# Visits of one tiling mode gathered, dense products ahead of the first scores, context keys between the first transpositions: three attention layers on eight cores

## Chip, cores, metric

One Trainium2 chip, eight cores. Each core works on one batch element, with no exchange between cores. The metric is the device time in microseconds of the slowest core. All arithmetic is float32.

## What is computed

Per batch element there are 128 tokens of width 160 (x) and 77 context rows of width 256. The reference, cut to its steps:

```python
# layer 0: cross attention, 20 heads of 8, over the 77 context rows
# (its object, other and IP parts of the keys are empty here)
x = softmax(q k^T / sqrt(8)) v @ wo0 + b0 + x          # q = x wq0; k, v = ctx wk0, ctx wv0
# layer 1: self attention, 20 heads of 64 (INNER = 1280)
n = layer_norm(x, ln1);  x = x + attention(n, n,   a1_wq, a1_wk, a1_wv, a1_wo, a1_bo)
# layer 2: cross attention, 20 heads of 64
n = layer_norm(x, ln2);  x = x + attention(n, ctx, a2_wq, a2_wk, a2_wv, a2_wo, a2_bo)
# feed forward, inner width 640
n = layer_norm(x, ln3);  a, gate = split(n @ w1 + b1)
x = (a * gelu(gate)) @ w2 + b2 + x
```

## The kernel before

The program is written by hand, engine by engine: each of `@block.tensor` (PE), `scalar` (ACT), `vector` (DVE), `gpsimd` (POOL) and `sync` (SP, loads) holds its instructions in the order in which they run, and semaphores tie them. Nothing reorders them, so an instruction that waits holds up everything behind it on its engine. The eight PSUM banks are handed out by a table, `psum_places` (L82): each row of it gives banks to named tiles in the order of use, `free(name)` on PE waits until the tile that had the bank before was drained, and `is_filled`/`is_drained` are the two semaphores of a bank.

The work of PE, in order:

- **Start.** Six products of a tile of zeros (`warm`, L268), then keys and queries of layer 0 (CK, CQ, and the last 32 of the 160 columns apart, CQT and CKT, L430 to L434). The width of 160 is 128 + 32. The 32 rows or columns that are left over ("tails") are products of the array in a smaller tiling: weights of 32 rows by 128 columns, or of 128 rows by 32 columns. The profile writes the shape of the weights behind the tile names, 32\*128 or 128\*32. `scores0` (L272) makes the scores of four heads at once from masked keys: four products on four groups of 32 rows, the fifth on the tail.
- **Layer 0.** Values (CV), three more products of zeros, then `turn` (L297), which transposes the probabilities of four heads with four products; `context_keys` (L360) computes the keys of layer 2, which depend on the context alone, in ten blocks, as filler between the steps; `heads0` (L308) multiplies with the values (128\*32 weights); `residual` (L341) puts x and the bias, a product of one row (1\*128), into the output's bank; then the output product and its 32-row tail (L463, L465).
- **Norm.** DVE's `normalise` takes mean and variance, POOL the root, PE turns the result (`turn_normalised`, L377) into LTT (the tail, four times over the partitions) and LT; `normalised_tail` (DVE) and `normalised` (ACT) write `ntail` and `nT`.
- **Layer 1.** `qk_tails` and `qk_mains` (L403, L407) over `tails` (L384, L393, weights 32\*128, four row groups side by side) and `mains` (L396, L400, weights 128\*128): tiles Q1 g and K1 g hold two blocks of 128 columns each. `scores(1, pair)` (L278, weights 64\*128) needs four of them drained. `self_values` (L411: L417 tails of 320 columns, L420 mains) comes in two halves. Then `turn`, `heads` (L326, weights 128\*64) and `output` (L350) alternate by pair of groups. The exponentials are ACT's (`exps`, L555), the row maxima and reciprocals DVE's, the division by the sum POOL's (`divide`, L834, in place, before `turn`).
- **Layer 2** the same, with `tails`/`mains` of Q2 in five tiles, and `context_values` as filler. **Feed forward**: FG c (gate) and FV c (value), one block per tile, in three rounds of tails and mains; then the bias and five products of `gated` with w2 (L537).

The order of PE around layer 1, as an example:

```python
            qk_tails(0, 1); qk_mains(0); qk_mains(1)
            qk_tails(2, 3); qk_mains(2); scores(1, 0); qk_mains(3)
            qk_tails(4); qk_mains(4); scores(1, 1)
            self_values((0, 1)); scores(1, 2); self_values((2, 3))
            turn(1, 0); turn(1, 1); turn(1, 2); heads(1, 0); turn(1, 3)
            residual(1); heads(1, 1); turn(1, 4)
            output(1, 0); output(1, 1); heads(1, 2); output(1, 2)
```

SP issues nearly all loads, in the order of use: `first_k` in two, `second`, `wk2` in two transfers (columns 0 to 1023 and the rest, L217 and L218, each with a semaphore), tails and main rows of each weight (`load_w1`, in two). ACT issues `first_q`, `first_q_tail`, `x`, `bias` and `vectors` before its first activation.

Of the kernel before, what the change touches and what calls it, by code (L numbers as in the profile page):

```python
# [27 lines left out]
WIDE = 1024  # L28

# [7 lines left out]
WARM_UP, WARM_SCORES, WARM_AFTER_A2 = 6, 3, 10  # L37
# [32 lines left out]
def qk_tail(name, g):  # L70
    return 2 * (g % 2) + (name == "K1"), 256 * (g // 2)


def q2_tail(g):
    return g % 4, 256 * (g // 4)


def ff_tail(name, c):
    return 2 * (c % 2) + (name == "FV"), 128 * (c // 2)


def psum_places():  # L82

    rows = [
        ((3, 4, 5, 7), [("CK",), ("CQ",), ("CQT",), ("CKT",)]),
        ((0, 1, 2, 6, 7), [("S", 0, g) for g in range(GROUPS)]), ((5,), [("CV",)]),
        ((3, 4, 0, 1, 5), [("T", 0, g) for g in range(GROUPS)]), ((2, 6, 3), [("AV", 0, 0), ("RT",), ("OUT", 0)]),
# [4 lines left out]
        ((4, 5, 0, 1, 6), [("T", 1, g) for g in range(GROUPS)]), ((7, 2), [("AV", 1, 0), ("AV", 1, 1)]), ((3, 4), [("OUT", 1), ("AV", 1, 2)]),  # L92
        ((5, 0), [("V2", 2), ("V2", 0)]), ((1, 2), [("LT", 1), ("LTT", 1)]),
        ((4, 6, 7, 5, 3), [("Q2", g) for g in range(GROUPS)]),
        ((0, 1, 2, 4, 6, 7), [("S", 2, n) for n in range(2 * PAIRS)]), ((3,), [("V2", 1)]),
        ((5, 0, 2, 4, 6), [("T", 2, g) for g in range(GROUPS)]), ((1, 3, 5), [("AV", 2, n) for n in range(PAIRS)]), ((7,), [("OUT", 2)]),
        ((0, 2), [("LT", 2), ("LTT", 2)]),
        ((1, 3, 4, 6), [("FG", 0), ("FV", 0), ("FG", 1), ("FV", 1)]), ((5, 0, 2, 7), [("FG", 2), ("FV", 2), ("FG", 3), ("FV", 3)]),
        ((1, 3), [("FG", 4), ("FV", 4)]), ((4,), [("F2",)]),
    ]  # L100
    place, used = {}, {}
    for banks, names in rows:
        for at, name in zip(banks, names):
            place[name] = (at, used.get(at, 0))
            used[at] = used.get(at, 0) + 1
    return place


def two_layers(nc, d, out):
    place = psum_places()  # L110
    ctx = ExitStack()
    with ctx:
# [56 lines left out]
        ld_k0, ld_k1, ld_q, ld_q_tail, ld_second, ld_x, ld_vectors = (sem(f"ld_{n}") for n in ("k0", "k1", "q", "q_tail", "second", "x", "vectors"))  # L169
        ld_wk2, ld_wk2_last, ld_wv2, ld_wv2_last, ld_wo1, ld_wo2, ld_w2 = (sem(f"ld_{n}") for n in ("wk2", "wk2_last", "wv2", "wv2_last", "wo1", "wo2", "w2"))  # L170
        ld_w1 = [sem(f"ld_w1_{j}") for j in range(5)]
        ld_tail = [sem(f"ld_tail_{j}") for j in range(5)]
        zeros_ready, ones_ready, zeroed_v0, zeroed_ctx, zeroed_v2 = (sem(n) for n in ("zeros_ready", "ones_ready", "zeroed_v0", "zeroed_ctx", "zeroed_v2"))
        own_mask_ready = sem("own_mask_ready")
        max_done, recip_done, norm_done = sem("max_done"), sem("recip_done"), sem("norm_done")
        exp_done, summed, spread0, divided0 = (sem(n) for n in ("exp_done", "summed", "spread0", "divided0"))
        stats_done, rstd_done, z_done = sem("stats_done"), sem("rstd_done"), sem("z_done")
        y_done, stored = sem("y_done"), sem("stored")
# [27 lines left out]
        TAIL_LOADS = {WQ1: 2, WK1: 2, WQ2: 4, WFF: 4, WV1: 4}  # L206

        @block.sync
        def _(sp):
# [4 lines left out]
            def load_rows(w, source, loaded, loaded_last):  # L214

                rows = source.rearrange("(c p) n -> p c n", p=128)
                sp.dma_start(w[:, :, 0:WIDE], rows[:, :, 0:WIDE]).then_inc(loaded, 16)  # L217
                sp.dma_start(w[:, :, WIDE:], rows[:, :, WIDE:]).then_inc(loaded_last, 16)  # L218

            def load_w1(j):  # L220
                sp.dma_start(w1[:, j, 0:WIDE], d["w1"][j][:, 0:WIDE]).then_inc(ld_w1[j], 16)
                sp.dma_start(w1[:, j, WIDE:], d["w1"][j][:, WIDE:]).then_inc(ld_w1[j], 16)

            def load_tail(j, to, rows, source):
                sp.dma_start(to[row_group(rows), 0:source.shape[1] * source.shape[2]].rearrange("p (s n) -> p s n", n=source.shape[2]), source).then_inc(ld_tail[j], 16)

            def tail_rows(j):
                return d["tails"][j][0:TAIL, :]

            load_rows(wk2, d["wk2"], ld_wk2, ld_wk2_last)  # L230
            for j, rows in ((WQ1, 0), (WK1, 1)):
                tiles = tail_rows(j).rearrange("p (s n) -> p s n", n=256)
                load_tail(j, tails_qk, rows, tiles[:, 0::2, :])
                load_tail(j, tails_qk, 2 + rows, tiles[:, 1::2, :])
                load_w1(j)
            for n in range(4):
                load_tail(WV1, tails_v, n, tail_rows(WV1).rearrange("p (s n) -> p s n", n=V1N)[:, n:n + 1, :])
            load_w1(WV1)
            sp.dma_start(wo1[:, :, :], d["wo1"].rearrange("(m p) n -> p m n", p=128)).then_inc(ld_wo1, 16)
            load_rows(wv2, d["wv2"], ld_wv2, ld_wv2_last)  # L240
            tiles = tail_rows(WQ2).rearrange("p (s n) -> p s n", n=256)
            for g in range(4):
                load_tail(WQ2, tails_q2, g, tiles[:, g::4, :])
            load_w1(WQ2)
            sp.dma_start(wo2[:, :, :], d["wo2"].rearrange("(m p) n -> p m n", p=128)).then_inc(ld_wo2, 16)
            values, gates = (tail_rows(WFF)[:, FFI * part:FFI * part + FFI].rearrange("p (s n) -> p s n", n=128) for part in range(2))
            for odd in range(2):
                load_tail(WFF, tails_ff, 2 * odd, gates[:, odd::2, :])
                load_tail(WFF, tails_ff, 2 * odd + 1, values[:, odd::2, :])
# [7 lines left out]
        def _(pe):  # L257
# [14 lines left out]
            def scores0(g):  # L272
                dst = bank("S", 0, g)
                free("S", 0, g)
                rows = (q0[row_group(g), :], k0[row_group(g), :]) if g < GROUPS - 1 else (q0_tail[:, :], k0_tail[:, :])
                nc.tensor.matmul(dst[:, 0:4 * CTX], rows[0], rows[1], start=True, stop=True).then_inc(*fills("S", 0, g))  # L276
# [107 lines left out]
            def tails(w, layer, tiles, count, weights, at):  # L384
# [3 lines left out]
                for name in tiles:  # L388
                    free(*name)
# [510 lines left out]
```

## Time and profile before

| | |
|---|---|
| median of 3 runs | 86.57 us (86.22 to 88.42) |
| the profiled execution | 86.39 us |
| its span on the slowest core (4) | 84.6 us |
| spans of the eight cores | 81.7 to 84.6 us |
| busy in that span: PE, weight loads, DVE, ACT, POOL | 76.6, 61.4, 35.0, 34.8, 14.6 us |
| moved by DMA, and read from HBM | 9.89 MB, 9.71 MB |

The span runs from the first to the last instruction of the core; the rest of the execution's time, 1.8 us, lies around it. Every float32 product is two records (two MATMUL, and two LDWEIGHTS on the line PEld); a transposition is one. In the chain of waits a piece is given by its start, its length and the count of records.

### The profile page before, as it was taken

The page shows a single profiled execution, that of the slowest core. Times are in us where ns is not written, and L with a number is a line of the kernel's source. Part 1 is how long each engine was busy: PE and PEld are TensorE (multiplying, and loading weights), DVE is VectorE, ACT ScalarE, POOL GpSimd, SP SyncE. Part 2 cuts the span into 40 slices and gives each one's busy share as a digit, 9 for nine tenths or more (in the row PEclk, how much of TensorE's full clock was granted, in tenths as well). Part 3 has the DMA queues.
Part 4 walks back from the last instruction along what each step waited for, and adds up shares of the span by engine and source line. Part 5 has one row for each costly group of instructions (what it writes and reads, how often), then busy time and mean ns, then how long its engine had stood idle before and what let it go on. Part 6 is the DMA issues. An engine that isn't in the chain of part 4 may idle for free.

```text
span 84.6 us, 1740 instructions; the slowest of 8 cores (81.7 to 84.6 us)
## 1 busy us (share of the span) xinstructions
PE 76.6 (91%) x638; PEld 61.4 (73%) x638; DVE 35.0 (41%) x94; ACT 34.8 (41%) x142; POOL 14.6 (17%) x21
## 2 busy tenths in 40 slices
PE   5989999899999999999499979899986998889980
PEld 5964589778898888666387964698646696878860
DVE  1010595850560437585920307143687030453320
ACT  0502099422034217799043011434896520723500
POOL 7920000000020000444440002000347100010000
PEclk9999999999999999999999999999999999999999
DMA  1989899999999999800000000000000000000001
GB/s 24 232 230 276 263 318 284 282 304 316 352 320 277 260 282 313 262 20 0 0 8 0 0 0 0 0 0 8 0 0 0 0 0 8 0 0 0 0 0 39
DMA packets 8025, 9.89 MB, mean 117 GB/s; under 512 B 785, under 2 KB 6737, under 8 KB 8018
## 3 DMA queue, kind: packets, MB, share of 16 engines
q1 hardware_dynamic: 7536, 9.51, 38.9%
q10 hardware_dynamic: 482, 0.29, 1.5%
q8 instruction: 5, 0.08, 0.4%
q14 instruction: 2, 0.02, 0.1%
HBM read 9.71 MB, written 0.08 MB: 116 GB/s over the span
## 4 chain that ended last, share of the span: by engine, by line
PE 80%; DMA 5%; ACT 4%; DVE 4%; issue 2%; POOL 1%; SPq 0%; DVEq 0%
PE bank L260 29%; PE bank L400 13%; PE bank L337 7%; PE bank L293 6%; PE bank L393 6%; PE bank L305 5%; DMA first_k<-in_first_k 5%; PE bank L420 3%; PE bank L276 3%; ACT probs L561 3%; PE bank L270 3%; PE bank L316 2%; PE bank L537 2%; PE bank L417 2%; DVE probs_t L707 1%
## 5 line engine op out<-in xcount | busy, mean ns | idle before, releaser
L561 ACT ACTIVATE probs<-bank,nmax 128x77 f32<-128x77 f32 (+1 forms) x52 | 16.9, 358 | 6.2 <-DVE nmax L667 6.2
L838 POOL TENSOR_TENSOR probs<-probs,recip 128x512 f32<-128x512 f32 (+1 forms) x10 | 8.7, 871 | 24.7 <-DVE recip L680 24.7
L561 ACT ACTIVATION_READ_ACCUMULATOR probs<-bank,nmax 128x1 f32 x52 | 11.6, 223 | 0.0
L400 PE MATMUL bank<-nT,w 128*128 128x128 f32 x80 | 11.3, 286 | 0.0
L400 PEld LDWEIGHTS bank<-nT,w 128*128 128x128 f32 x80 | 9.6, 191 | 1.1
L305 PE MATMUL bank<-second,probs 128*77 128x128 f32 (+1 forms) x60 | 8.6, 284 | 0.9 <-POOL probs L838 0.9
L667 DVE TENSOR_REDUCE nmax<-bank 128x4 f32<-128x308 f32 (+3 forms) x17 | 7.9, 496 | 3.4 <-PE bank L293 2.3
L305 PEld LDWEIGHTS bank<-second,probs 128*77 128x77 f32 (+1 forms) x60 | 7.1, 152 | 2.6 <-issue 2.4
L592 ACT ACTIVATE oT<-bank 128x512 f32<-128x512 f32 (+1 forms) x6 | 3.2, 526 | 12.4 <-PE bank L337 12.4
L270 PE MATMUL bank<-zeros 128*128 128x128 f32 x38 | 6.8, 348 | 1.1 <-DVE zeros L655 1.1
L842 POOL TENSOR_TENSOR rstd<-ve,half 128x1 f32<-128x1 f32 x3 | 1.7, 552 | 34.5 <-DVE ve L735 34.5
L270 PEld LDWEIGHTS bank<-zeros 128*128 128x128 f32 x38 | 6.4, 258 | 1.1 <-DVE zeros L655 1.1
L260 PE MATMUL bank<-wo,oT 128*128 128x160 f32 x40 | 6.3, 304 | 1.0 <-ACT oT L592 1.0
L260 PEld LDWEIGHTS bank<-wo,oT 128*128 128x128 f32 x40 | 5.5, 190 | 1.4 <-ACT oT L592 1.4
L707 DVE COPY probs_t_ctx<-bank 77x512 f32<-77x512 f32 x7 | 4.7, 673 | 4.4 <-PE bank L305 4.4
L260 PE MATMUL bank<-first_k,wk 128*128 128x96 f32 x40 | 5.6, 282 | 0.3 <-ACT probs L561 0.3
L293 PE MATMUL bank<-k,qT 64*128 64x128 f32 (+1 forms) x80 | 5.7, 283 | 0.0
L260 PEld LDWEIGHTS bank<-first_k,wk 128*128 128x128 f32 x40 | 4.8, 191 | 1.1 <-issue 0.6
L293 PEld LDWEIGHTS bank<-k,qT 64*128 64x128 f32 x80 | 4.9, 187 | 0.9 <-issue 0.4
L260 PE MATMUL bank<-wv,first_k 128*77 128x512 f32 (+1 forms) x12 | 4.7, 526 | 0.0
L707 DVE COPY probs_t<-bank 128x512 f32<-128x512 f32 x4 | 2.7, 682 | 4.3 <-PE bank L305 4.3
L716 DVE COPY k<-bank 128x256 f32<-128x256 f32 x5 | 2.1, 425 | 5.0 <-PE bank L400 5.0
(95 smaller groups left out, 98.6 us busy)
## 6 DMA issues: line engine op xcount, KB each, us to landing
w<-in_w SPq DMA_DIRECT2D x5, 512.0 KB, 8.5
wo<-in_wo SPq DMA_DIRECT2D x2, 800.0 KB, 11.0
wk<-in_wk SPq DMA_DIRECT2D x1, 1024.0 KB, 9.9
wv<-in_wv SPq DMA_DIRECT2D x1, 1024.0 KB, 14.7
w<-in_w SPq DMA_DIRECT2D x5, 128.0 KB, 8.9
w<-in_w SPq DMA_DIRECT2D x1, 400.0 KB, 6.6
second<-in_second SPq DMA_DIRECT2D x1, 384.0 KB, 6.3
first_k<-in_first_k SPq DMA_DIRECT2D x2, 128.0 KB, 3.3
```

The lines of the kernel that those rows point to most:

```text
L260: done = nc.tensor.matmul(dst, lhsT, rhs, start=first and k == 0, stop=last and k == len(terms) - 1)
L270: nc.tensor.matmul(banks[at][:, 0:TOK], zeros[:, :], zeros[:, :], start=True, stop=True)
L293: done = nc.tensor.matmul(bank("S", a, 2 * pair + odd)[:, n * keys:n * keys + keys], qT[rows, m, :], k[rows, m, :], start=True, stop=True)
L305: done = nc.tensor.transpose(dst[0:keys, j * TOK:j * TOK + TOK], probs[:, g, j * keys:j * keys + keys], ident)
L337: done = nc.tensor.matmul(dst[r:r + 64, n * TOK:n * TOK + TOK], v[:, h * HD1:h * HD1 + HD1], probs_t[a][:, g, j * TOK:j * TOK + TOK], star ...
L393: nc.tensor.matmul(bank(*name)[:, m * TOK:m * TOK + TOK], weights[row_group(r), col + m * 128:col + m * 128 + 128], ntail[row_group(r), :] ...
L400: done = nc.tensor.matmul(bank(*name)[:, m * TOK:m * TOK + TOK], w1[:, w, col:col + 128], nT[:, :], start=False, stop=(m == len(cols) - 1))
L561: done = nc.scalar.activation(probs[:, g, c], bank("S", a, tile)[:, j * keys:j * keys + keys], ACT.Exp, bias=nmax[:, a, g, first + j:first ...
L592: nc.scalar.activation(oT[:, blocks[0]:blocks[-1] + 1, :], bank("AV", a, pair)[:, 0:len(blocks) * TOK].rearrange("p (m t) -> p m t", t=TOK ...
L667: done = nc.vector.tensor_reduce(nmax[:, a, g, first:first + n], bank("S", a, tile)[:, 0:n * keys].rearrange("p (j n) -> p j n", n=keys), ...
L707: nc.vector.tensor_copy(probs_t[a][0:keys, g, :], bank("T", a, g)[0:keys, :]).then_inc(*drains("T", a, g))
L838: nc.gpsimd.tensor_tensor(p, p, recip[:, a, g, :].unsqueeze(2).broadcast_to([128, 4, keys]), ALU.mult).then_inc(norm_done, 1)
```

## The change

1. **Start.** `WARM_SCORES` (three products of zeros ahead of the first `turn`) goes; `WARM_KEYS`, two of them, comes between the first query product and the second half of CK. The tails of layer 0 become products of the whole array: `xT_tail`/`wq0_tail`, `bias`, `ones` and `o0_tail` are padded to 128 rows with zeros (memsets on POOL and DVE), CQT and CKT compute columns 32 to 159 in place of the last 32, and the tail heads are read from rows 96 to 127 (`row_group(3)`), beside the other four score products.
2. **Layer 0.** `context_keys` is called 2, 2, 1, 1, 4 blocks at a time, the first two ahead of the first `turn`; `residual(0)` moves behind `turn_reciprocals`. The reciprocals of the sums are taken for 20 values and then copied out to 160.
3. **Layer 1.** Q and K share four-block tiles P 0 to P 5 (`QK_TILES`), all twenty tail products stand in one visit, all four parts of `self_values` in one, all five `turn` in a row, all three `heads` in a row, all outputs in a row.
4. **Layer 2.** Q2 in four tiles of 3, 2, 3 and 2 blocks (`TEN_TILES`), all ten tails and all ten mains together, the three `scores` together; `output(2, 0)` and `turn(2, 4)` ahead of `heads(2, 1)`, which is followed by `heads(2, 2)`.
5. **Feed forward.** The same `ten_tails` and `ten_mains`, the gates first.
6. **Loads.** `wk2`, `wv2` and each `w1` in one transfer; `x` and `vectors` move from ACT's queue to SP's, behind `wk2`; `first_q_tail` and `bias` are issued after the memset of their tiles.
7. PSUM places, and the order on ACT and DVE, follow.

```diff
-WARM_UP, WARM_SCORES, WARM_AFTER_A2 = 6, 3, 10
+WARM_UP, WARM_KEYS, WARM_AFTER_A2 = 6, 2, 10
+QK_TILES = (("Q", 0, 4, 0, 0), ("K", 0, 4, 1, 0), ("Q", 4, 4, 2, 0), ("K", 4, 4, 3, 0), ("Q", 8, 2, 0, 512), ("K", 8, 2, 1, 512))
+TEN_TILES = ((0, 3), (3, 2), (5, 3), (8, 2))
...
+            sp.dma_start(wk2[:, :, :], d["wk2"].rearrange("(c p) n -> p c n", p=128)).then_inc(ld_wk2, 16)
+            sp.dma_start(x_in[:, :], d["x"]).then_inc(ld_x, 16)
+            sp.dma_start(vectors[:, :], d["vectors"]).then_inc(ld_vectors, 16)
...
             products(queries0, [(wq0[:, 0:MAIN], xT)], True, False)
+            warm(WARM_KEYS, 0)
             pe.wait_ge(ld_k1, 16)
...
-            products(queries0, [(wq0_tail[0:TAIL, 0:MAIN], xT_tail[0:TAIL, :])], False, True).then_inc(*fills("CQ"))
-            products(bank("CQT")[0:TAIL, 0:TOK], [(wq0[:, MAIN:DIM], xT), (wq0_tail[0:TAIL, MAIN:DIM], xT_tail[0:TAIL, :])]).then_inc(*fills("CQT"))
-            products(bank("CKT")[0:TAIL, 0:CTXP], [(wk0[:, c, MAIN:DIM], ctxT[:, c, :]) for c in range(2)]).then_inc(*fills("CKT"))
+            products(queries0, [(wq0_tail[:, 0:MAIN], xT_tail)], False, True).then_inc(*fills("CQ"))
+            products(bank("CQT")[:, 0:TOK], [(w[:, TAIL:DIM], t) for w, t in ((wq0, xT), (wq0_tail, xT_tail))]).then_inc(*fills("CQT"))
+            products(bank("CKT")[:, 0:CTXP], [(wk0[:, c, TAIL:DIM], ctxT[:, c, :]) for c in range(2)]).then_inc(*fills("CKT"))
...
-            pe.wait_ge(*is_drained("CQ"))
-            warm(WARM_SCORES, place[("CQ",)][0])
+            context_keys(range(0, 2))
             turn(0, 0)
             turn(0, 1)
+            context_keys(range(2, 4))
             turn(0, 2)
-            context_keys(range(0, 2))
+            context_keys(range(4, 5))
             turn(0, 3)
...
             scores(1, 1)
-            self_values((0, 1))
             scores(1, 2)
-            self_values((2, 3))
-            turn(1, 0)
-            turn(1, 1)
-            turn(1, 2)
-            heads(1, 0)
-            turn(1, 3)
+            self_values(range(4))
+            for g in range(GROUPS):
+                turn(1, g)
             residual(1)
-            heads(1, 1)
-            turn(1, 4)
-            output(1, 0)
-            output(1, 1)
-            heads(1, 2)
-            output(1, 2)
+            for pair in range(PAIRS):
+                heads(1, pair)
+            for pair in range(PAIRS):
+                output(1, pair)
...
-            act.dma_start(x_in[:, :], d["x"]).then_inc(ld_x, 16)
-            act.dma_start(bias[:, :], d["bias"].unsqueeze(0)).then_inc(ld_x, 16)
-            act.dma_start(vectors[:, :], d["vectors"]).then_inc(ld_vectors, 16)
+            act.wait_ge(zeroed_bias, 1)
+            act.dma_start(bias[0:1, :], d["bias"].unsqueeze(0)).then_inc(ld_bias, 16)
```

The order on PE, first at the start of layer 0, from the scores on (wk is the weight of the context keys, probs the probabilities that are transposed, x128 the columns written). Before:

```order
L276 MATMUL bank<-k_tail,q_tail 128x308
L260 MATMUL bank<-second,first_k 77x160 x2
L270 MATMUL bank<-zeros 128x128 x3
L305 MATMUL bank<-second,probs 77x128 x12
L260 MATMUL bank<-first_k,wk 128x96 x4
L305 MATMUL bank<-second,probs 77x128 x8
```

Now:

```order
L262 MATMUL bank<-k_tail,q_tail 128x308
L245 MATMUL bank<-second,first_k 77x160 x2
L245 MATMUL bank<-first_k,wk 128x96 x4
L292 MATMUL bank<-second,probs 77x128 x8
L245 MATMUL bank<-first_k,wk 128x96 x4
L292 MATMUL bank<-second,probs 77x128 x4
L245 MATMUL bank<-first_k,wk 128x96 x2
L292 MATMUL bank<-second,probs 77x128 x4
```

The first product with wk now stands ahead of every transposition, behind the values alone.

Second, PE in layer 1 from the tails of Q and K to the values. Before:

```order
L393 MATMUL bank<-ntail,tails_qk 128x128 x8
L400 MATMUL bank<-nT,w 128x128 x8
L393 MATMUL bank<-ntail,tails_qk 128x128 x8
L400 MATMUL bank<-nT,w 128x128 x4
L293 MATMUL bank<-k,qT 128x128 x8
L400 MATMUL bank<-nT,w 128x128 x4
L393 MATMUL bank<-ntail,tails_qk 128x128 x4
L400 MATMUL bank<-nT,w 128x128 x4
L293 MATMUL bank<-k,qT 128x128 x8
L417 MATMUL bank<-tails_v,ntail 128x320 x2
L420 MATMUL bank<-w,nT 128x320 x2
L293 MATMUL bank<-k,qT 128x128 x4
```

Now:

```order
L386 MATMUL bank<-ntail,tails_qk 128x128 x20
L374 MATMUL bank<-nT,w 128x128 x12
L280 MATMUL bank<-k,qT 128x128 x8
L374 MATMUL bank<-nT,w 128x128 x8
L280 MATMUL bank<-k,qT 128x128 x12
L424 MATMUL bank<-tails_v,ntail 128x320 x4
L427 MATMUL bank<-w,nT 128x320 x4
```

The counts of each kind are the same; fourteen pieces (with one more pair of L417 and L420 behind those shown) became seven.

Third, PE in layer 1 behind that, through the attention's output. Before:

```order
L305 MATMUL bank<-second,probs 128x128 x12
L337 MATMUL bank<-probs_t,v 64x128 x8
L305 MATMUL bank<-second,probs 128x128 x4
L260 MATMUL bank<-xb,second 128x160
L260 MATMUL bank<-bias,ones 128x160
L337 MATMUL bank<-probs_t,v 64x128 x8
L305 MATMUL bank<-second,probs 128x128 x4
L260 MATMUL bank<-wo,oT 128x160 x8
L337 MATMUL bank<-probs_t,v 64x128 x4
L260 MATMUL bank<-wo,oT 128x160 x2
```

Now:

```order
L292 MATMUL bank<-second,probs 128x128 x20
L245 MATMUL bank<-xb,second 128x160
L245 MATMUL bank<-bias,ones 128x160
L324 MATMUL bank<-probs_t,v 64x128 x20
L245 MATMUL bank<-wo,oT 128x160 x10
```

All five transpositions now stand ahead of the first product with v.

## Rows read from the trace of the kernel before

**Rows 1.** The page: busy time, share and instructions; and the chain by engine

```profile
PE 76.6 (91%) x638; PEld 61.4 (73%) x638; DVE 35.0 (41%) x94; ACT 34.8 (41%) x142; POOL 14.6 (17%) x21
...
PE 80%; DMA 5%; ACT 4%; DVE 4%; issue 2%; POOL 1%; SPq 0%; DVEq 0%
```

**Rows 2.** Chain of waits, core 4, layer 1: start us, us, what, records

```profile
25.85 0.66 PE bank L393 x16
26.50 1.98 PE bank L400 x16
...
29.14 1.09 PE bank L400 x8
30.23 1.09 PE bank L293 x16
...
32.41 0.64 PE bank L393 x8
...
35.24 0.74 PE bank L417 x4
35.97 1.28 PE bank L420 x4
```

**Rows 3.** Timeline, core 4: weight loads of context keys behind a 32-row product

```profile
22.35 1.86 PEld L260 LDWEIGHTS bank<-first_k,wk 128*128 128x128 f32 x16 [0.17 <-issue]
```

**Rows 4.** Spans and mean granted TensorE clock: the slowest core

```profile
core 4: 84.6 us, clock 1.000
```

**Rows 5.** Timeline of PE, core 4: zeros, first tails of layer 1

```profile
11.99 1.49 PE L270 MATMUL bank<-zeros 128*128 128x128 f32 x6
...
25.78 0.73 PE L393 MATMUL bank<-ntail,tails_qk 32*128 32x128 f32 x16
```

**Rows 6.** The same of core 1, with the values' wait for their load

```profile
8.56 0.74 PE L260 MATMUL bank<-second,first_k 128*77 128x160 f32 x4 [0.87 <-DMA second<-in_second]
9.13 0.83 PE L270 MATMUL bank<-zeros 128*128 128x128 f32 x6
...
22.88 0.73 PE L393 MATMUL bank<-ntail,tails_qk 32*128 32x128 f32 x16
```

**Rows 7.** Line L218, core 2: issue of the last part of wk2, its landing

```profile
L218 SPq DMA_DIRECT2D wk<-in_wk x1: 469/469/469, 2.6 to 2.6; - x1
...
DMA to landing us min/median/max: 11.6/11.6/11.6
```

**Rows 8.** Chain of waits, core 4, layer 0

```profile
15.37 1.13 PE bank L260 x8
16.50 0.87 PE bank L305 x8
```

**Rows 9.** Timeline, core 4, layer 1: a maximum, two exponentials, a division, a copy

```profile
31.35 0.69 DVE L667 TENSOR_REDUCE nmax<-bank 128x4 f32<-128x512 f32 x1 [0.66 <-PE bank L293]
...
37.38 0.38 ACT L561 ACTIVATE probs<-bank,nmax 128x128 f32<-128x128 f32 x1
...
38.75 0.40 ACT L561 ACTIVATE probs<-bank,nmax 128x128 f32<-128x128 f32 x1
38.84 1.04 POOL L838 TENSOR_TENSOR probs<-probs,recip 128x512 f32<-128x512 f32 x1 [1.08 <-DVE recip L680]
...
41.45 0.68 DVE L707 COPY probs_t<-bank 128x512 f32<-128x512 f32 x1
```

**Rows 10.** Timeline, core 4: statistics of an output (L731), later tails (L393), the end

```profile
50.63 0.33 DVE L731 BATCH_NORM_STATS2 stats<-bank 128x6 f32<-128x160 f32 x1 [3.37 <-PE bank L260]
...
53.90 0.73 PE L393 MATMUL bank<-ntail,tails_q 32*128 32x128 f32 x16 [0.28 <-DVE ntail L748]
...
73.02 0.33 DVE L731 BATCH_NORM_STATS2 stats<-bank 128x6 f32<-128x160 f32 x1 [3.37 <-PE bank L260]
...
75.95 0.50 PE L393 MATMUL bank<-ntail,tails_ff 32*128 32x128 f32 x8 [0.28 <-DVE ntail L748]
...
82.18 0.33 DVE L825 TENSOR_TENSOR y<-bank,xb 128x160 f32<-128x160 f32 x1 [1.49 <-PE bank L537]
```

More of the change, by code:

```diff
@@ L224, in load_tail @@
[L224 to L234, printed above, removed]
+                sp.dma_start(w1[:, j, :], d["w1"][j]).then_inc(ld_w1[j], 16)
@@ L244, in _ @@
+            for r, (first, count) in enumerate(TEN_TILES):
+                load_tail(WQ2, tails_q2, r, 0, 128 * first, 128 * count)
             load_w1(WQ2)
             sp.dma_start(wo2[:, :, :], d["wo2"].rearrange("(m p) n -> p m n", p=128)).then_inc(ld_wo2, 16)
[L246 to L249, printed above, removed]
+            for r, (first, count) in enumerate(TEN_TILES):
+                load_tail(WFF, tails_ff, r, 0, 128 * ((first + FB) % MB), 128 * count)
@@ L386, in tails, with qk_mains, ten_tails @@
+            def qk_mains(n):
+                kind, first, count, _, _ = QK_TILES[n]
+                w = WQ1 if kind == "Q" else WK1
+                pe.wait_ge(*is_drained("LT", 0))
+                pe.wait_ge(ld_w1[w], 16)
+                for m in range(count):
+                    done = mains(w, bank("P", n), m, 128 * (first + m), m == count - 1)
+                done.then_inc(*fills("P", n))
+            def ten_tails(w, layer, name, weights):
                 pe.wait_ge(*is_drained("LTT", layer))
@@ L403, in qk_tails @@
-            def qk_tails(*groups):
-                pe.wait_ge(ld_tail[WQ1], 16 * TAIL_LOADS[WQ1])
-                tails(WK1, 0, [(name, g) for g in groups for name in ("Q1", "K1")], 2, tails_qk, qk_tail)
-            def qk_mains(g):
-                for w, name in ((WQ1, "Q1"), (WK1, "K1")):
-                    mains(w, 0, (name, g), (256 * g, 256 * g + 128))
+                for n in range(len(TEN_TILES)):
+                    free(name, n)
+                for m in range(3):
+                    for n, (first, count) in enumerate(TEN_TILES):
+                        if m < count:
+                            nc.tensor.matmul(bank(name, n)[:, m * TOK:m * TOK + TOK], weights[row_group(n), m * 128:m * 128 + 128], ntail[row_group(n), :],
+                                             start=(m == 0), stop=False)
@@ L411, in self_values, with ten_mains @@
+            def ten_mains(w, layer, name, n, shift):
+                pe.wait_ge(*is_drained("LT", layer))
+                pe.wait_ge(ld_w1[w], 16)
+                first, count = TEN_TILES[n]
+                for m in range(count):
+                    done = mains(w, bank(name, n), m, 128 * ((first + m + shift) % MB), m == count - 1)
+                done.then_inc(*fills(name, n))
             def self_values(parts):
@@ L814, in _ @@
             reciprocals(2, 4)
[L815 to L816 removed]
+            turned(2, 3)
             normalise(2)
```

292 lines of the change are left out of this document (141 added, 151 removed), and 4 rows, old and new, of the table rows.

## The prediction

> **What bounds the kernel now.** I began with the page: PE is busy for 91% of the span and holds 80% of the chain that ended last [rows 1]. So the time is a sum of PE's pieces, and the chain, read in order of time, gives each piece its price. In layer 1, eight products of L400 took 1.98 us and four took 1.09 us [rows 2]: 0.89 for four more is 0.22 a product, and 1.09 - 0.89 leaves 0.20 that belongs to no product. Every piece in that stretch carries it, and each stands between products whose weights have another shape. The weight loads say what it is: 0.17 us in which the first load behind a 32-row product doesn't start, though nothing but PE itself is awaited [rows 3]. A change of tiling costs 0.2 us, whatever it is made for.
>
> The start was read next, core by core, since cores differ there. The six records of zeros took 1.49 us on core 4 and 0.83 on core 1 [rows 5, 6]; that is the array at 1.2 and at 2.4 GHz, although the printed clock is 1.000 [rows 4]. Core 4, the slowest, reaches the first tails of layer 1 at 25.78 us, core 1 at 22.88. Then I looked for what the new order would make PE wait for: the landing of `wk2`. On core 2 its last part was issued at 2.6 and took 11.6 us [rows 7], so it landed at 14.2; that was the latest of the eight.
>
> **The change, part by part.** From the two orders I count changes of tiling: start 6, now 2; layer 0 7, now 4; projections of layer 1 14, now 7; its attention 7, now 2; projection and scores of layer 2 7, now 4; its attention 7, now 4; feed forward 8, now 2. That is 56 and 25; 31 times 0.2 would be 6.2 us. What is really paid has to be worked out by stage, as new waits stand in some.
>
> *Start to the tails of layer 1.* PE's products up to the values get denser (fewer changes, no 32-row tails but full products, two more of zeros). None of this sets the end, because the first context keys now stand ahead of all transpositions and need all of `wk2`. PE is through with the values at about 9.5 to 12 us, by the clock (core 1 began them at 8.56 for a load [rows 6], core 4 ended three products of zeros behind them at 13.48 [rows 5]). The whole of `wk2` lands at 14.2 on core 2; `x`, 80 KB, no longer travels ahead of it. Bounds: the first part's landing on that core, about 13.1, and 14.2; I take 13.9, near the row. From the first context key to the tails took 10.41 us before (15.37 to 25.78 [rows 8, 5]). Now twelve more transpositions stand in that stretch, 0.11 each by eight in 0.87 [rows 8], so +1.3; three changes fewer, -0.6; and the last four key products no longer cover the wait for `ntail`, about 0.9 from LTT to the tails as in layer 2, against LT's own 0.45, so +0.4. That makes 11.5, and the tails start at 13.9 + 11.5 = 25.4 against 25.78: **-0.4**. The shorter reciprocal, the padded bias and ACT's waits for memsets are covered: all are done before the keys. With the bounds: -1.2 to -0.1.
>
> The gap in front of `wk2` is also a matter of the clock. Core 1 had 0.87 us without work there and its zeros behind it ran at 0.83 us for six records, at full speed [rows 6]; by that row the sum stays. The Trainium skill speaks against the change here: "TensorE: Matmul & The Clock Gate", section "HAM oscillation", says that PE waiting for loads between bursts of products goes back to half clock, and that each new burst then starts slow. By that rule the sum would end 1.6 us higher, with the price of the first rival.
>
> *Projections of layer 1, to the end of the first scores.* Before: 25.85 to 31.32 [rows 2]. Now: twenty tails in six rounds. A round of four products side by side costs as much as a round of two (eight in two rounds 0.66, four in two rounds 0.64 [rows 2]), so 0.2 + 6 x 0.22 = 1.5. Twelve mains 0.2 + 12 x 0.22 = 2.9, scores 1.09. Sum 5.5 against 5.47: **0**.
>
> *From there to the output of layer 1.* I call the end of the first scores 0. Eight mains 1.98. DVE now has two maxima of 0.69 ahead of the copy of P 3, 0.68 [rows 9], done at 2.15, so PE waits 0.2. Two scores in one visit, 1.09 + 0.44, to 3.7. V tails, four side by side, one round for the old two, 0.74; V mains 0.2 + 4 x 0.53 = 2.3 (two took 1.28), to 6.8. ACT's five groups of exponentials take 1.37 each (37.38 to 38.75 [rows 9]) plus 0.1 or 0.2 and end at 8.5, and the last division (1.04 on POOL) at 10.1. Hence PE, free at 6.8, has all five transpositions done only at 10.6, with some 1.5 us of waiting inside: **this is what is late next**. Residual 0.54, heads 0.2 + 20 x 0.11 = 2.4, output 0.2 + 10 x 0.27 = 2.9: the output is full at 16.5. Before it was at 50.6 - 31.3 = 19.3 [rows 10]. **-2.8**. If the waits that the old order hid came on top (1.5 us), -1.3; if PE had none, -4.3.
>
> *Norm and fillers* between output and tails: unchanged in layer 1 (50.63 to 53.90) and layer 2 (73.02 to 75.95 [rows 10]). **0**.
>
> *Layer 2, tails to output.* Before 53.90 to 73.0, 19.1. PE's projection and scores save three changes and one round, 0.8, but the first scores come 0.6 later, since all ten mains stand ahead of them; so ACT's exponentials end 0.3 later, and the third transposition waits for POOL as before. After it one visit of `heads` fewer, and two changes less: I get 18.1. **-1.0**, between 0 (exponentials decide) and -1.4 (all changes paid).
>
> *Feed forward.* Before 75.95 to 82.18, 6.2 us. Now tails 0.93 in three rounds, mains 0.2 + 10 x 0.22 = 2.4, bias 0.27 without a change, five products at 0.27, held by DVE's products with the gate, 0.4 each: 5.2. **-1.0**.
>
> *Sum.* -0.4 + 0 - 2.8 - 1.0 - 1.0 = -5.2. From the profiled execution, 86.39, that gives 81.2. The median is 0.2 above that execution, hence **81.4 us**.
>
> **Rivals.**
>
> *The clock falls in the new gap.* PE used to work through the landing of `wk2`; now it stands idle from about 9.5 to 13.5 us on cores whose clock rose early, and more of them will have, since the start is denser. If one core then drops to 1.2 GHz, the first products behind the wait run at half speed. Bounds from rows: 0, and the difference between cores 4 and 1, 2.9 us, for the whole slow spell that core 4 had. I take 1.6: the time is 83.0. For it: one core of eight is enough, as the slowest counts. Against: core 1 had gaps of up to 0.9 us there and kept its clock, though none was so long. The Trainium skill's page on the clock gate, section "HAM oscillation", has it so; no row here shows a fall.
>
> *The saved changes turn into waits.* If the exponentials and divisions bound both attentions, the gains of layers 1 and 2 (3.8) are given back in part or whole, and 85.2 is the end. For it: ACT and POOL already ended waits of PE there. Against: together they are busy for far less than PE [rows 1].
>
> *The load is early.* `wk2` lands at 12.5 on all cores: the tails start at 24.0, and the time is 80.0.
>
> *Slower.* PE's long idle stretches, the start's and those ahead of the fourth and fifth transposition in both attentions, each cost the clock for as long as core 4's slow spell: 3 x 2.9 = 8.7 on top of 81.4 is 90.1. It decides from the second such spell on (2 x 2.9 is over 5.2). Against: core 1 kept full speed over its wait [rows 6], and the waits in the attentions are split into pieces by transpositions.
>
> *The change doesn't do what it says*, that is, a change of tiling costs nothing when the pieces are longer, as the 0.2 is drain that overlaps: then only the V tails' round and the layer 2 round go, 0.8 us, and it ends at 85.6. The constant 0.20 for pieces of four and of eight products speaks against it.
>
> **Chances.** Forecast 0.56; clock falls in the gap 0.24; early load 0.08; saved changes become waits 0.07; nothing saved 0.03; slower 0.02. The first three are faster than 84.8, that is by over 2%, about what a measurement of this kernel can tell from no change, and with some of the waits' case that is 0.92; within 2% 0.06; slower 0.02. The range reaches down to the early load, 79.8, and up past the fallen clock to 83.6. Left out are the cases in which the waits or nothing saved decide, and the slower one.
>
> **What would show it.** Right: the chain has seven pieces between the tails and the values of layer 1; PE has one wait of some microseconds at the first product with `wk2`, ended by a DMA; tails of layer 1 near 25 us on the slowest core; waits of PE on POOL at the third to fifth transposition of layer 1, together about 1.5 us; the records of the first keys behind the gap 0.12 us apart (twice that: the clock fell). Wrong: PE waiting for `wk2` beyond 14.5 us, or maxima that come late enough to hold the transpositions past 11 us behind the first scores, or pieces whose length per product has grown.

## Result: 84.0 us, faster by 3%, above the forecast's range

| | before | changed |
|---|---|---|
| median (range) | 86.8 us (86.2 to 88.4) | 84.0 us (83.4 to 85.1) |
| the profiled execution | 86.39 us | 85.11 us |
| span of the slowest core in it | 84.6 us (core 4) | 83.3 us (core 1) |

The ratio is 0.970, with a 95% interval of 0.963 to 0.976. The forecast was 81.4 us, with 83.6 as the end of its range. Here and below, runs in which a whole die was held at a lower clock are left out of medians and ranges, and a ratio compares only runs within 1.5% of the fastest of their kernel, so that the profiled execution of 85.1 us is not in the ratio above.

The page of the changed kernel, its busy line, its chain by engine, the granted clock in 40 slices, and the groups and the load that concern `wk2`:

```profile
PE 71.2 (85%) x636; PEld 61.4 (74%) x636; DVE 32.6 (39%) x92; ACT 34.2 (41%) x141; POOL 15.4 (18%) x23
...
PEclk9999998555999999999999999999999999999999
...
PE 64%; DMA 15%; DVE 6%; POOL 5%; ACT 4%; issue 3%; SPq 1%; DVEq 0%
...
L245 PE MATMUL bank<-first_k,wk 128*128 128x96 f32 x40 | 7.2, 339 | 4.4 <-DMA wk<-in_wk 4.4
...
wk<-in_wk SPq DMA_DIRECT2D x1, 1280.0 KB, 12.2
```

Against [rows 1] PE's part of the chain fell from 80 to 64% and DMA's rose from 5 to 15%: the end of `wk2`'s load now lies on the path. The three slices with a 5 behind it are the loss. The mean clock by core says on how many cores that happened; not one of the eight has 1.000, as core 4 had before [rows 4]. Two of them:

```profile
core 1: 83.3 us, clock 0.959
...
core 4: 81.4 us, clock 0.958
```

PE's timeline on core 1, with the wait in front of a group in brackets:

```profile
9.25 0.74 PE L245 MATMUL bank<-second,first_k 128*77 128x160 f32 x4
14.40 1.99 PE L245 MATMUL bank<-first_k,wk 128*128 128x96 f32 x8 [4.42 <-DMA wk<-in_wk]
16.19 1.91 PE L292 MATMUL bank<-second,probs 128*77 128x128 f32 x8
17.89 1.86 PE L245 MATMUL bank<-first_k,wk 128*128 128x96 f32 x8
```

The same core by stretches of 1 us (busy shares of PE, PEld, DVE, ACT and POOL, then the granted clock, DMA share, GB/s):

```profile
12.00:13.00 1.00, 0.00 (x0) 0.00 (x0) 0.00 (x0) 1.00 (x7) 0.00 (x0) 1.00 0.98 316
13.00:14.00 1.00, 0.00 (x0) 0.00 (x0) 0.00 (x0) 0.60 (x4) 0.00 (x0) 0.93 1.00 319
14.00:15.00 1.00, 0.60 (x3) 0.63 (x4) 0.00 (x0) 0.00 (x0) 0.00 (x0) 0.50 0.98 292
...
19.00:20.00 1.00, 1.00 (x7) 1.00 (x7) 0.00 (x0) 0.00 (x0) 0.00 (x0) 0.50 0.94 294
20.00:21.00 1.00, 1.00 (x8) 1.00 (x8) 0.29 (x1) 0.00 (x0) 0.00 (x0) 0.66 1.04 327
21.00:22.00 1.00, 1.00 (x16) 0.84 (x16) 0.87 (x3) 0.34 (x1) 0.00 (x0) 1.00 0.93 304
```

PE stands idle for 4.42 us. At the end of it the clock goes from 1.00 to 0.50, that is from 2.4 to 1.2 GHz, and PE, busy all the time from 14.4 on, has it back only in the slice from 20. The eight records of the first keys take 1.99 us, against 1.13 on core 4 before [rows 8].

Behind the tails of layer 1 the clock is whole. Core 4's chain of waits (start, length, what, records) and DVE's statistics of the two outputs, to be held against [rows 2 and 10]:

```profile
27.43 1.61 PE bank L386 x40
...
33.06 1.98 PE bank L374 x16
...
39.62 3.07 POOL probs L834 x3
...
42.83 0.63 PE bank L292 x4
...
52.55 0.94 PE bank L406 x20
...
73.91 0.94 PE bank L406 x20
...
79.01 0.33 DVE y L819
```

```profile
49.28 0.33 DVE L727 BATCH_NORM_STATS2 stats<-bank 128x6 f32<-128x160 f32 x1 [6.12 <-PE bank L245]
...
70.98 0.33 DVE L727 BATCH_NORM_STATS2 stats<-bank 128x6 f32<-128x160 f32 x1 [5.00 <-PE bank L245]
```

| step, core 4 | before | forecast | measured |
|---|---|---|---|
| start to tails of layer 1 | 25.78 | 25.4 | 27.43 (core 1: 29.37) |
| to the end of the first scores | 5.47 | 5.5 | 5.63 |
| to the statistics of layer 1 | 19.3 | 16.5 | 16.22 |
| norm, to the tails of layer 2 | 3.27 | 3.27 | 3.27 |
| to the statistics of layer 2 | 19.12 | 18.1 | 18.43 |
| norm and zeros, to the tails of FF | 2.93 | 2.93 | 2.93 |
| FF, to y | 6.23 | 5.2 | 5.10 |

From the tails on the forecast said -4.8 us, and it is 56.40 - 51.58 = -4.82. Only the first line missed: on the slowest core it is +3.6 in place of -0.4. 3.6 - 4.8 = -1.2, which is the difference of the two profiled executions, -1.28.

### The profile page after: what moved, and what is told of

It is laid out like the page before. It is cut to its first block, busy times and chain, and to the rows that moved or that the text cites. A ratio compares the mean times of both kernels' runs of the same rounds, so it can differ in the third digit from the quotient of the medians.

```text
span 83.3 us, 1707 instructions; the slowest of 8 cores (79.6 to 83.3 us)
## 1 busy us (share of the span) xinstructions
PE 71.2 (85%) x636; PEld 61.4 (74%) x636; DVE 32.6 (39%) x92; ACT 34.2 (41%) x141; POOL 15.4 (18%) x23
## 4 chain that ended last, share of the span: by engine, by line
PE 64%; DMA 15%; DVE 6%; POOL 5%; ACT 4%; issue 3%; SPq 1%; DVEq 0%
PE bank L245 22%; DMA wk<-in_wk 15%; PE bank L374 12%; PE bank L292 7%; PE bank L324 5%; PE bank L280 5%; POOL probs L834 5%; ACT probs L553 3%; PE bank L255 3%; PE bank L303 2%; PE bank L406 2%; PE bank L386 2%; PE bank L529 2%; PE bank L427 2%; DVE ntail L744 2%
## 5 line engine op out<-in xcount | busy, mean ns | idle before, releaser
L553 ACT ACTIVATION_READ_ACCUMULATOR probs<-bank,nmax 128x1 f32 x52 | 12.2, 235 | 0.0
L292 PE MATMUL bank<-second,probs 128*77 128x128 f32 (+1 forms) x60 | 10.2, 307 | 2.2 <-POOL probs L834 2.2
L292 PEld LDWEIGHTS bank<-second,probs 128*77 128x77 f32 (+1 forms) x60 | 7.8, 166 | 4.4 <-issue 4.0
L245 PE MATMUL bank<-first_k,wk 128*128 128x96 f32 x40 | 7.2, 339 | 4.4 <-DMA wk<-in_wk 4.4
L245 PEld LDWEIGHTS bank<-first_k,wk 128*128 128x128 f32 x40 | 6.8, 256 | 4.9 <-issue 4.9
L374 PE MATMUL bank<-nT,w 128*128 128x128 f32 x80 | 10.0, 280 | 0.0
L703 DVE COPY probs_t_ctx<-bank 77x512 f32<-77x512 f32 x6 | 4.1, 676 | 10.2 <-PE bank L292 10.2
L568 ACT ACTIVATE probs_t_ctx<-bank 77x512 f32<-77x512 f32 x4 | 2.4, 605 | 9.5 <-PE bank L292 9.5
L727 DVE BATCH_NORM_STATS2 stats<-bank 128x6 f32<-128x160 f32 x3 | 1.0, 332 | 11.8 <-PE bank L245 11.8
L572 ACT ACTIVATE qT<-bank 128x512 f32<-128x512 f32 (+1 forms) x3 | 1.6, 526 | 5.9 <-PE bank L374 5.9
## 6 DMA issues: line engine op xcount, KB each, us to landing
w<-in_w SPq DMA_DIRECT2D x5, 640.0 KB, 10.6
wo<-in_wo SPq DMA_DIRECT2D x2, 800.0 KB, 13.6
wk<-in_wk SPq DMA_DIRECT2D x1, 1280.0 KB, 12.2
```

The costliest lines, as they stand in the source:

```text
L245: done = nc.tensor.matmul(dst, lhsT, rhs, start=first and k == 0, stop=last and k == len(terms) - 1)
L292: done = nc.tensor.transpose(dst[0:keys, j * TOK:j * TOK + TOK], probs[:, g, j * keys:j * keys + keys], ident)
L374: return nc.tensor.matmul(dst[:, n * TOK:n * TOK + TOK], w1[:, w, col:col + 128], nT[:, :], start=False, stop=last)
L553: done = nc.scalar.activation(probs[:, g, c], bank("S", a, tile)[:, j * keys:j * keys + keys], ACT.Exp, bias=nmax[:, a, g, first + j:first ...
L568: nc.scalar.activation(probs_t[a][0:keys, g, :], bank("T", a, g)[0:keys, :], ACT.Copy).then_inc(*drains("T", a, g))
L703: nc.vector.tensor_copy(probs_t[a][0:keys, g, :], bank("T", a, g)[0:keys, :]).then_inc(*drains("T", a, g))
```

## Experiments

Eleven kernels, in three sets. The theory: PE's wait for the single load of `wk2` lets the clock fall, and the slow products behind it are the loss. Its main rival: the load itself lands too late, and the clock is a small part.

**Zeros in the wait.** Both run the changed kernel with products of zeros between the values and the first keys; nothing waits for them.

```diff
             products(bank("CV")[0:CTX, 0:DIM], [(ctxT[:, c, 0:CTX], wv0[:, c, :]) for c in range(2)]).then_inc(*fills("CV"))
+            warm(12, place[("CQ",)][0])      # z6: 6
             context_keys(range(0, 2))
```

z12: 

> Edit: twelve products of zeros behind the values of layer 0, ahead of the first context key; nothing else. Theory A (the wait for wk2 leaves PE idle for 2.4 to 4.4 us, and that idleness takes TensorE to 1.2 GHz for the next 3 to 7 us): PE is idle for less than 2 us there, the granted clock stays 1.00 on all or nearly all cores, the first tails of layer 1 start some 11.6 us after the first key on every core, and the time is about 81.5 us. Theory B (the late landing of wk2 alone costs the time, the clock's spell is hidden under it): 84.0 us, as in the changed kernel.

z6: 

> Edit: six products of zeros in the same place, a half dose: PE idle for some 1 to 3 us. Theory A: the clock falls on fewer cores than in the changed kernel, time between 82 and 84 us. Theory B: 84.0 us.

z12 ran in 82.6 us (81.6 to 83.5; ratio 0.960, 0.948 to 0.972), z6 in 83.0 (82.8 to 84.6). These times alone don't decide between theory and rival: z12's interval overlaps the changed kernel's (0.963 to 0.976), it was measured in another set of runs, and 82.6 lies between the two expectations. The trace does. PE's timeline of z12, core 5:

```profile
8.96 2.84 PE L255 MATMUL bank<-zeros 128*128 128x128 f32 x24
12.74 1.10 PE L245 MATMUL bank<-first_k,wk 128*128 128x96 f32 x8 [0.93 <-DMA wk<-in_wk]
13.68 1.04 PE L292 MATMUL bank<-second,probs 128*77 128x128 f32 x8
```

The load lands when it landed, and still the keys take 1.10 us and no core's clock falls in the start. All eight reach the tails at 24.3 to 25.7 us. From the first key to the tails it is 11.94 us on every core, where the changed kernel needs 13.6 to 15.0. So the fall costs 1.65 to 3.1 us. In the profiled run of z6 two cores fell and six did not. One that did not, and one that did:

```profile
core 0 of [0, 1, 2, 3, 4, 5, 6, 7], span 80.4 us
...
14.48 1.10 PE L245 MATMUL bank<-first_k,wk 128*128 128x96 f32 x8 [3.43 <-DMA wk<-in_wk]
...
core 4 of [0, 1, 2, 3, 4, 5, 6, 7], span 81.0 us
...
13.36 1.10 PE L245 MATMUL bank<-first_k,wk 128*128 128x96 f32 x8 [3.08 <-DMA wk<-in_wk]
14.30 1.38 PE L292 MATMUL bank<-second,probs 128*77 128x128 f32 x8
15.47 1.86 PE L245 MATMUL bank<-first_k,wk 128*128 128x96 f32 x8
```

Core 4 fell only after its first keys, in the transpositions; core 0, with the longer wait, did not fall, and ended 0.6 us ahead of it though its load came 1.1 us later. In each of the six runs of z6 two to five cores have a mean clock below 0.98. Even so its time, 83.0, can't be told from z12's.

**The load in five parts** (parts5), each with its semaphore, so that the first keys wait for 256 KB:

```diff
-            sp.dma_start(wk2[:, :, :], d["wk2"].rearrange("(c p) n -> p c n", p=128)).then_inc(ld_wk2, 16)
+            for part in range(5):
+                cols = slice(256 * part, 256 * part + 256)
+                sp.dma_start(wk2[:, :, cols], d["wk2"].rearrange("(c p) n -> p c n", p=128)[:, :, cols]).then_inc(ld_wk2[part], 16)
...
-                    pe.wait_ge(ld_wk2, 16)
+                    pe.wait_ge(ld_wk2[m // 2], 16)
```

> Edit: wk2 is loaded in five transfers of 256 columns (two blocks) each with its own semaphore, each pair of context keys waits for its own part. Theory A: the first keys start near 9.5 us, PE is never idle for 2 us, the clock stays at 1.00, the tails of layer 1 start near 23 us, time about 79.5 us. Theory B: the first part comes earlier, 82.5 us, whatever the clock does. A third: the last parts land as late as before (about 12.5 to 14 us) and PE then waits for them with smaller gaps, clock kept, 80.5 us.

Measured: 79.6 us (77.7 to 81.4). PE on core 0:

```profile
7.70 0.77 PE L248 MATMUL bank<-second,first_k 128*77 128x160 f32 x4
8.60 1.10 PE L248 MATMUL bank<-first_k,wk 128*128 128x96 f32 x8
```

No wait, no fall, and the tails begin at 20.8 us here and by 23.9 on the last core. The start is now bound by ACT's exponentials: on core 0 the chain of waits lies on ACT from 7.6 to 12.3 us, but for 0.3 us. The median is 4.4 us below the changed kernel's, more than the zeros gave, since the wait itself went too.

**Two parts, and five parts without the change.** halves is the changed kernel with the two transfers of before; b_parts is the kernel before with the five.

halves: 

> The changed kernel with wk2 in the two transfers of the kernel before (1024 columns, then 256, each with its semaphore). If the start failed only because the whole weight was put into one wait, this gives most of it back: the first part lands about 1.1 us before the last, PE waits 1.1 us less, fewer cores fall, 82 to 83 us. If the placing of the key products ahead of the transpositions is what counts, the first part still lands behind 12.5 us, PE waits 1.3 to 3.3 us, some cores fall, and the slowest core decides: 83 to 84.

b_parts: 

> The kernel before with wk2 in five parts and nothing else. Before, PE came to the first keys at 12.5 to 15.4 us, when the load had about landed, so the five parts should give at most what the cores with the early clock waited there, 0.5 to 1 us on one or two cores, and nothing on the slowest: 86 to 87, within 1% of the kernel before. If the five parts by themselves were worth the 4 us that they brought in the changed kernel, it would be 83.

halves: 83.0 us (83.0 to 83.3); b_parts: 86.9 (86.2 to 87.2), ratio 1.002 (0.997 to 1.006), no difference. In halves cores 2 and 6 waited 3.28 and 3.67 us and had a mean clock of 0.958; four others had 0.978, two kept theirs. So merging the two loads cost about 1 us (by the medians of two sets of runs). The other 3.4 us that parts5 gains come from parts small enough for keys that stand so early; moving four of the key blocks back behind three transpositions, next, gains only 0.8. And the parts alone are worth nothing where PE comes to the keys at 12.8 to 16.1 us, when the weight is there: in the changed kernel they are worth 4.4.

**The keys behind three transpositions** (keys_behind):

```diff
-            context_keys(range(0, 2))
             turn(0, 0)
             turn(0, 1)
-            context_keys(range(2, 4))
             turn(0, 2)
+            context_keys(range(0, 4))
```

> Edit: the first four blocks of context keys stand behind the first three turns of layer 0 instead of ahead of and between them. PE is no longer held in front of the turns by wk2, but has little to do before wk2 lands. Theory A: PE is still idle for most of the time from 9.5 us to the landing, in two or three shorter pieces, so the clock falls on some or all cores and the time is 82.5 to 83.5 us. Theory B (what costs is that the turns are held): 82.0 us.

83.2 us (82.7 to 83.5). In the profiled run six of eight cores kept the clock and ended at 77.0 to 77.7, below every core of z12, since the transpositions no longer wait for the load. The other two, 80.3 and 81.4 us, set the time. Core 2:

```profile
11.05 0.63 PE L292 MATMUL bank<-second,probs 128*77 128x128 f32 x4 [0.64 <-ACT probs L552]
14.05 4.07 PE L245 MATMUL bank<-first_k,wk 128*128 128x96 f32 x20 [2.36 <-DMA wk<-in_wk]
```

The 20 records took 2.44 us on core 5 and 4.07 here.

**What made PE so early?** The kernel before with padded tails in layer 0 (b_pad), and with two products of zeros behind the first query product (b_zeros):

```diff
+            warm(2, 0)                                      # b_zeros
-            products(queries0, [(wq0_tail[0:TAIL, 0:MAIN], xT_tail[0:TAIL, :])], False, True)
+            products(queries0, [(wq0_tail[:, 0:MAIN], xT_tail)], False, True)   # b_pad; CQT, CKT alike
```

b_pad: 

> Base: the kernel before. Edit: only the padded tails of layer 0's queries and keys (full products in place of 32-row and 32-column ones, fifth score product beside the other four). Theory A (a start without 32-row and 32-column products is what brings TensorE to 2.4 GHz near 6 us): most or all cores run the scores (L276) in 0.80 us for the eight records in place of 1.41, scores end about 2 us earlier, and where PE then has nothing to do before the first exponentials the clock may fall again; time 84.5 to 86.5. Theory B (the two products of zeros behind the first query are what brings it): scores at 1.41 us on most cores, as before, time 86 to 87.

b_zeros: 

> Base: the kernel before. Edit: only the two products of zeros between the first query product and the second half of CK. Theory A: the clock is as late as before on most cores, time 86 to 87.5. Theory B: most cores run the eight score records in 0.80 us, time 84.5 to 86.5.

b_pad 87.4 us (two runs, 85.4 and 89.4), b_zeros 87.1 (85.1 to 87.8), before 87.2 beside them. Each alone brings the high clock before the scores on most cores of its profiled run (six and seven of eight, where the kernel before had two and b_parts three), so the two can't be ranked. Neither makes the kernel faster beyond doubt: PE then waits at the first keys, 0.84 us for ACT or 0.9 to 1.7 for `wk2`, and in b_pad core 4 fell and ended last, at 87.6:

```profile
13.77 1.99 PE L261 MATMUL bank<-first_k,wk 128*128 128x96 f32 x8 [1.54 <-DMA wk<-in_wk]
```

Its clock stood at 0.50 until 23 us, and from the first key to the tails it took 15.0 us, where the other seven cores took 10.4. This is the changed kernel's fault, without the change and behind a shorter wait, and it cost 4.6 us, more than any core of the changed kernel lost.

**What is a saved change of tiling worth?** tails_apart is parts5 with the tails of P 4 and P 5 in a visit of their own ahead of `qk_mains(4)`; l1_old is parts5 with PE's old order of turns, heads and outputs in layer 1, and ACT and DVE as changed.

tails_apart: 

> Base: the changed kernel with wk2 in five transfers (parts5). Edit: the tail products of P 4 and P 5 stand in a visit of their own, between the mains of P 3 and P 4, two changes of tiling more, the same products. If a change costs 0.2 us: from the first tails of layer 1 to the start of the second scores 0.4 us more than in parts5, less the 0.1 that PE waited for the copy of P 3 there, so +0.3 to +0.4. If the drain overlaps: 0.

l1_old: 

> Base: parts5. Edit: the old order of turns, heads and outputs in layer 1's attention on PE (heads of the first pair between the third and the fourth turn, and so on: five changes of tiling more), the orders on ACT and DVE left as in the changed kernel. If PE's waits on POOL bound that stretch (the third to fifth turn), the work of heads(1, 0) hides in them and the output of layer 1 comes within 0.5 us of parts5, before or behind. If the changes decide: 1.0 us later.

tails_apart: 79.7 us (78.3, 81.0), no verdict by itself. PE on core 6, first of tails_apart, then of parts5:

```profile
21.36 1.17 PE L389 MATMUL bank<-ntail,tails_qk 32*128 32x128 f32 x32 [0.28 <-DVE ntail L748]
...
29.30 1.61 PE L283 MATMUL bank<-k,qT 64*128 64x128 f32 x24
```

```profile
21.84 1.61 PE L389 MATMUL bank<-ntail,tails_qk 32*128 32x128 f32 x40 [0.37 <-DVE ntail L747]
...
29.50 1.61 PE L283 MATMUL bank<-k,qT 64*128 64x128 f32 x24
```

7.94 against 7.66 us, 0.28 for two changes, and the same on all eight cores of both within 0.01. Over the whole rest of the span it is 54.34 against 53.96 on core 6, 0.38; the other cores without a fall give 0.2 to 0.4. That makes 0.14 a change by the stretch and 0.1 to 0.2 by the rest, and 0.20 was the forecast's.

l1_old: 82.8 us (82.6, 82.9). On core 3 the tails of layer 1 to those of layer 2 took 28.1 us, 3.0 more than in the changed kernel. PE's waits there:

```profile
36.67 1.09 PE L327 MATMUL bank<-probs_t,v 128*64 128x128 f32 x16 [0.92 <-ACT probs_t L576]
...
39.28 1.09 PE L327 MATMUL bank<-probs_t,v 128*64 128x128 f32 x16 [0.39 <-issue]
...
42.23 2.41 PE L248 MATMUL bank<-wo,oT 128*128 128x160 f32 x16 [1.27 <-ACT oT L592]
```

Neither price that I had set down held. The expectation counts five changes more; with the bias as a full product here it is four, which at 0.2 are 0.8, and about 2 us more are waits, because ACT's copies stand in an order made for the other one. That the order on ACT is the reason was not tested apart. The run doesn't price the changes; it shows that PE's old order doesn't go with ACT's new one.

**Zeros in the attentions' waits.** parts5 still ended between 77.7 and 81.4 us, with a clock of 0.978 or 0.979 on one or two cores in three of its four runs. By stretches, core 1 of parts5 in layer 2:

```profile
55.00:58.00 3.00, 1.55 (x12) 0.96 (x9) 2.79 (x8) 3.00 (x23) 1.86 (x3) 1.00 0.00 0
58.00:59.00 1.00, 0.77 (x9) 0.75 (x10) 0.20 (x2) 0.89 (x5) 0.40 (x2) 0.65 0.00 0
59.00:61.00 2.00, 2.00 (x16) 1.67 (x13) 0.00 (x0) 0.60 (x1) 0.53 (x1) 0.50 0.00 0
61.00:62.00 1.00, 1.00 (x7) 1.00 (x6) 0.65 (x1) 0.00 (x0) 0.00 (x0) 0.64 0.00 0
```

PE worked for 1.55 of 3 us there, in pieces between waits for POOL:

```profile
55.92 0.63 PE L295 MATMUL bank<-second,probs 128*77 128x128 f32 x4 [0.59 <-POOL probs L837]
57.41 0.63 PE L295 MATMUL bank<-second,probs 128*77 128x128 f32 x4 [0.86 <-POOL probs L837]
```

From the tails of layer 1 to its end this core took 55.56 us, where the seven others took 53.93 to 53.97: this fall cost 1.6 us. keep puts zeros into the waits:

```diff
             for g in range(GROUPS):
+                if g >= 3:
+                    free("T", 1, g)
+                    warm(1, place[("T", 1, g)][0])
                 turn(1, g)
...
-            turn(2, 1)
-            turn(2, 2)
+            for g in (1, 2):
+                free("T", 2, g)
+                warm(g + 1, place[("T", 2, g)][0])
+                turn(2, g)
```

> The changed kernel with wk2 in five parts, plus products of zeros where PE waits for POOL's divisions: one each ahead of the fourth and fifth transposition of layer 1, two and three ahead of the second and third of layer 2. Each takes 0.22 us and lies in waits of 0.37, 0.40, 0.59 and 0.86 us, so no step gets longer by more than 0.1. Theory (the clock fell between 58 and 62 us on one core because of these waits): no core has a mean granted clock under 0.99 in layers 1 and 2, the slowest span is under 77, and the time is 78 to 79, at or below the five-part kernel's 79.6. Rival (the fall in layer 2 has another cause): a core falls between 50 and 65 us as before, and the time is 79.6.

Measured: 78.0 us (77.8 to 78.1, five runs), ratio 0.898 (0.894 to 0.903), the best median of all; the fastest single run is one of parts5, 77.7. PE on core 1:

```profile
54.40 0.61 PE L258 MATMUL bank<-zeros 128*128 128x128 f32 x4
55.16 0.63 PE L295 MATMUL bank<-second,probs 128*77 128x128 f32 x4 [0.15 <-POOL probs L842]
55.63 0.83 PE L258 MATMUL bank<-zeros 128*128 128x128 f32 x6
56.65 0.63 PE L295 MATMUL bank<-second,probs 128*77 128x128 f32 x4 [0.19 <-POOL probs L842]
```

The waits of 0.59 and 0.86 us became 0.15 and 0.19, the transpositions stand as far apart as they stood, 1.2 and 1.5 us, and all eight cores show 1.000 in all five runs. That is no fall in 40 core executions, where parts5 had four in 32. The spread of the runs, 3.8 us in parts5, is 0.2. Not all of that need be the zeros' doing: in the profiled run of parts5 the slowest core, 5 (77.8 us), had no fall. Its clock rose late, its score products took 1.41 us in place of 0.80, and it reached the tails last, at 23.9. keep changes nothing there, and in its profiled run all eight cores had the scores at 0.80.

## Why the prediction missed

*Reading of the bound, and the price of a change of tiling.* Right: PE in sum, and about 0.20 a change, measured apart at 0.14 on all cores and at 0.1 to 0.2 over the rest of the span. From the tails on the new order saved 4.82 us, so neither the rival of saved changes that turn into waits nor the one of changes that cost nothing came.

*Projections, layer 1, layer 2, feed forward, norms.* Right within 0.35 us each and within 0.1 in their sum. What was late next in layer 1 was POOL's division, as forecast: the last transposition was done 10.4 us behind the first scores (43.45 - 33.06; the forecast had 10.6). PE waited for it in two pieces, 0.37 and 0.39 us, in front of the last two transpositions; the forecast had 1.5 us of waiting. What filled the rest are the transpositions themselves: their three pieces took 1.60, 0.63 and 0.63 us, 2.9 in place of 20 x 0.11 = 2.2. Two errors of some 0.7 us cancel here.

*Start to the tails.* This step failed: "by that row the sum stays". The row was core 1's wait of 0.87 us behind which its zeros ran at full speed [rows 6], and I let it speak for a wait of some 4 us. The wait was foreseen ("idle from about 9.5 to 13.5"), and so was its consequence, as a rival; but that got a chance of 0.24 and a price of 1.6 us. In the trace every core fell, and the slowest lost 3.0 us, the upper bound that the text had from core 4's slow start (2.9). Taken in parts, core 1's tails at 29.37 are 14.40 for the first key (13.9 forecast), 11.94 (11.5 forecast) and 3.0 for the clock. With the clock's 3.0 the forecast would have been 84.4, between the median of 84.0 and the profiled 85.1.

The Trainium skill, "TensorE: Matmul & The Clock Gate", section "HAM oscillation", says that loads between bursts of products bring the clock down and that each burst then begins slow. Here the trace agrees on core 1 (0.50 from 14 to 20 us), and z12 shows it by taking away the idleness alone. On cores 0 and 6 the burst did not begin slow: their first keys took 1.10 us, and the clock fell in the transpositions behind them.

*The 0.4.* 11.94 in place of 11.5: the second part of `heads0` waits 0.17 us for DVE's copy, and from the last product of the norm to the tails it is 1.05 us (26.38 to 27.43 on core 4 of the changed kernel), where 0.9 had been taken. The other 0.1 was not looked for.

*Early load.* It said 12.5 us on all cores. The first keys began at 12.1 to 14.4 us, 12.7 in the median, so most cores were near it. The slowest core, with 14.4, decides, and there the 13.9 taken was nearer.

*Slower.* Its mechanism exists, its size does not: the waits in layer 2 do bring the clock down on a core now and then (z12, parts5), but for 1.6 us, not 2.9 on every core and stage (55.56 and 55.54 us from the tails of layer 1 to the end on core 1 of parts5 and of z12, 53.96 without a fall). In z12, core 1 fell between 60 and 64 us.

What stays open: why a given core falls in one execution and not in another, with the same waits. Also, z12's start alone would give 25.7 + 54.0 + 1.8 = 81.5 us, as in its profiled run of 81.6. In its three other runs of the range the slowest core has a mean clock of 0.979 each time (80.5, 81.1 and 81.7 us); where the clock fell in them isn't shown.

## What to carry to other kernels

A denser start is worth nothing ahead of a load that can't come sooner, and it can cost: whoever gathers work ahead of a wait makes the wait longer, and here a wait of 2.4 to 4.4 us cost 1.7 to 3.1 us more in the work behind it, and in b_pad one of 1.54 us cost 4.6. So when an order is gathered, split the load that it waits for to the size of the first use, and fill what is left with products nobody waits for. The time of eight cores is that of the unluckiest: price such an event at its upper bound if it can happen on each core, and take even a bound like the 2.9 us here, read from one slow start, for a guess.

## What the hardware showed that I had not expected

- The clock fell behind a wait of 2.38 us (core 6 of the changed kernel) and of 1.54 (core 4 of b_pad), and not behind one of 3.43 (core 0 of z6, with six products of zeros just ahead) nor behind one of 1.52 (core 3 of b_pad, in the same run as core 4). The length of the last wait alone does not decide it.
- The fall need not show in the first products behind the wait. In halves, core 0 by stretches, PE had worked for over 1 us again:

```profile
12.00:13.00 1.00, 1.00 (x11) 1.00 (x11) 0.00 (x0) 1.00 (x8) 0.00 (x0) 1.00 0.82 262
13.00:14.00 1.00, 1.00 (x9) 1.00 (x8) 0.61 (x1) 0.41 (x4) 0.00 (x0) 0.68 0.97 321
```

- A printed mean clock of 1.000 does not say that the clock was high from the start: core 5 of parts5 has 1.000, and its eight score records took 1.41 us, those of the other seven cores 0.80.
- A `wk2` of 1280 KB landed 12.2 us behind its issue on core 1; its 256 KB parts landed after 7.5 in the median on core 5 of parts5. With the DMA engines over 0.9 busy in both, a fifth of the bytes took six tenths of the time. The row of parts5 among its DMA issues:

```profile
wk<-in_wk SPq DMA_DIRECT2D x5, 256.0 KB, 7.5
```
